# Mixture of experts: gate rows repeated over partitions by a DMA from DRAM, in place of a selection matmul

**Profiler page.** One profiled execution on the slowest core, in us unless ns is written; L12 is line 12 of the kernel. 1 busy time (PEld: TensorE's weight loads), 2 busy tenths in 40 slices (PEclk: granted clock), 3 DMA queues, 4 the chain that ended last, 5 costly groups with the idle time before them and its releaser, 6 DMA issues. The chain is left out here.

```text
span 1167.5 us, 16396 instructions
## 1 busy us (share of the span) xinstructions
PE 830.0 (71%) x5238; PEld 511.0 (44%) x5238; DVE 599.7 (51%) x2123; ACT 375.3 (32%) x591; POOL 197.7 (17%) x321
## 2 busy tenths in 40 slices
PE   4657422655696966874831367788955999999998
PEld 3535301534564643542621045666735444444443
DVE  4544841444564875996293444565645233333333
ACT  3232401322355642002322023343533233333333
POOL 3331600010013125533070000000121000000000
PEclk9859755887796787996966588898975999999999
DMA  4000132111100000000014311110000000000001
GB/s 160 1 1 19 48 121 85 60 58 49 43 4 1 1 1 0 1 0 1 2 40 111 111 72 48 44 47 39 3 2 10 9 14 18 18 19 13 18 18 45
DMA packets 32683, 39.49 MB, mean 34 GB/s; under 512 B 2778, under 2 KB 27994, under 8 KB 30310
## 3 DMA queue, kind: packets, MB, share of 16 engines
q1 hardware_dynamic: 32614, 38.62, 9.9%
HBM read 29.89 MB, written 7.34 MB: 32 GB/s over the span
## 5 line engine op out<-in xcount | busy, mean ns | idle before, releaser
L963 DVE CUSTOM_DVE_ANT_0 AR<-PS,AR 128x256 bf16<-128x256 f32 (+1 forms) x512 | 174.3, 388 | 214.8 <-PE PS L860 212.8
L875 PE MATMUL PS<-AR 128*128 128x256 bf16 (+1 forms) x512 | 128.6, 279 | 114.3 <-DMA AR<-AR 114.3
L1021 ACT ACTIVATE AR<-PS 128x768 f32<-128x768 f32 (+1 forms) x128 | 117.1, 917 | 248.0 <-PE PS L880 247.6
L1781 DVE TENSOR_TENSOR AR<-PS,AR 128x512 f32<-128x512 f32 x128 | 88.5, 692 | 160.3 <-ACT AR L1753 160.3
L860 PE MATMUL PS<-AR 96*128 96x256 bf16 (+1 forms) x512 | 104.9, 293 | 52.4 <-DMA AR<-parts 48.0
L1753 ACT ACTIVATE AR<-PS 128x512 f32<-128x512 f32 (+1 forms) x132 | 78.8, 597 | 180.9 <-PE PS L1810 172.0
L1793 PE MATMUL PS<-AR 128*128 128x512 f32 x256 | 130.9, 591 | 0.5 <-DVE AR L1781 0.5
L1810 PE MATMUL PS<-AR 128*128 128x512 f32 x256 | 130.8, 592 | 0.0
L875 PEld LDWEIGHTS PS<-AR 128*128 128x128 bf16 x512 | 53.0, 104 | 138.0 <-issue 121.8
L880 PE MATMUL PS<-AR 128*128 128x128 bf16 x768 | 83.7, 230 | 0.0
L1810 PEld LDWEIGHTS PS<-AR 128*128 128x128 f32 x256 | 47.9, 188 | 62.3 <-issue 61.5
(11 more groups left out here) (261 smaller groups left out, 1289.8 us busy)
## 6 DMA issues: line engine op xcount, KB each, us to landing
AR<-parts SPq DMA_DIRECT2D x48, 192.0 KB
AR<-parts SPq DMA_DIRECT2D x16, 576.0 KB
parts<-AR SPq DMA_DIRECT2D x16, 384.0 KB, 10.2
VA<-in_ctxT SPq DMA_DIRECT2D x8, 256.0 KB, 2.6
AR<-in_wup SPq DMA_DIRECT2D x32, 64.0 KB, 1.9
AR<-in_wdown SPq DMA_DIRECT2D x32, 64.0 KB, 1.9
W<-in_wts SPq DMA_DIRECT2D x2, 768.0 KB, 10.0
AR<-AR SPq DMA_DIRECT2D x96, 4.0 KB
```

The costliest lines, as they stand in the source:

```text
L875: pe.matmul(bk[:, t * S:t * S + S - q0], KS[:, bass.ds(slot(b) + pos * S + t * P, P)], QS[:, bass.ds(slot(b) + pos * S + q0, S - q0)], sta ...
L963: last = dve.tensor_tensor_reduce(junk[:, 2 * (pos % 4) + t, 0:KEYS[t]], PS[:, pos % 2, t * S:t * S + KEYS[t]], bias[:, t, 0:KEYS[t]], 1.0 ...
L1021: act.activation(PT[:, n % 4, :, 0:NCOL], PS[:, 2 + 2 * (n % 2):4 + 2 * (n % 2), 0:NCOL], ACT.Exp)\
L1781: dve.tensor_tensor(hw[c % 2], PS[:, 6 + c % 2, :], si[c % 2], ALU.mult)\
```

**Timings so far.**

| what | value |
|---|---|
| median of three runs | 1171.53 us |
| span of the profiled execution | 1167.5 us |
| norm, gates and their transposes, 866 to 901 us | 35 us, TensorE busy 15.44, granted clock 0.50 |
| x into the accumulators and shared expert, 901 to 914 us | 13 us, TensorE busy 12.72, granted clock 0.86 |
| the 32 pairs, 914 to 1163 us | 249 us, TensorE busy 248.47, granted clock 1.00 |
| VectorE busy, ScalarE busy in the pairs | 88.54 us, 77.54 us |
| DMA in the pairs | 16 GB/s, engines busy 6% |

**Computes.**

```python
xf = x.reshape(T, D)                       # T = 2048 tokens, D = 128, already normed
shared = jax.nn.silu(xf @ Ws_up) @ Ws_down
aff = xf @ centroids.T
_, idx = jax.lax.top_k(aff + expert_biases, 8)
w = jax.nn.sigmoid(jnp.take_along_axis(aff, idx, axis=1))
w = w / (jnp.sum(w, axis=-1, keepdims=True) + 1e-08)
cw = jnp.zeros((T, E)).at[jnp.arange(T)[:, None], idx].add(w)
h = jax.nn.silu(jnp.einsum('td,edf->etf', xf, W_up))
y = jnp.einsum('etf,efd->etd', h, W_down)
routed = jnp.einsum('etd,te->td', y, cw)
return shared + routed                     # added to x by the caller
```

**Change tried.** The gates stay fp32. They are transposed to expert rows, copied out of PSUM and stored to a DRAM tensor of 64 x 2048. For each pair one DMA reads two rows of it, each 64 times over, into a tile of 128 partitions x 2048 (1 MB), with three such tiles and three buffers for the pair's weights. VectorE multiplies silu's output by a chunk of that tile, from SBUF instead of PSUM. The selection products, the selection matrix and the bf16 split are gone. Both blocks become one, x goes into the accumulators and the shared expert runs on TensorE ahead of the gate transposes, silu writes the shared expert's hidden values straight into the tile of the down product, the up products use four PSUM banks instead of two, and the pairs are unrolled on all engines. The diff is cut to the lines that are added and the main ones that go; of the old second block nothing is repeated, it stands above.

```diff
--- before.py
+++ after.py
@@ -66,7 +66,7 @@
...
-def build(nc, x, ctxT, wts, cols, rows, positions, wup, wdown, scratch, out):
+def build(nc, x, ctxT, wts, cols, rows, positions, wup, wdown, scratch, cwd, out):
...
@@ -1575,31 +1575,67 @@
         def experts(stats):
...
             HT = cut(T)
-            cwT = [cut(T, BF16) for _ in range(2)]
-            SEL = cut(EP // 2 * P, BF16)
+            CWT = cut(T)
+            CB = [cut(T) for _ in range(3)]
+            WU = [cut(P) for _ in range(3)]
+            WD = [cut(P) for _ in range(3)]
+            si = [cut(G) for _ in range(2)]
+            hw = [cut(G) for _ in range(2)]
...
-            cw = [cut(GT * E) for _ in range(2)]
-            rm = [cut(GT * E) for _ in range(2)]
+            cw = [cut(GT * E) for _ in range(NG)]
...
-            EH = E // 2
-            cp = [cut(GT * 2 * 3 * EH, BF16).rearrange("p (t f c) -> p t f c", t=GT, f=2) for _ in range(2)]
-            part = lambda u, a: cp[u][:, :, :, a * EH:(a + 1) * EH]
-            halves = lambda m: m.rearrange("p (t f j) -> p t f j", t=GT, f=2)
+            res = cut(T)
...
-            bankb = lambda u, k: bank(u, k).bitcast(BF16)
-            aff_ = lambda g: bank(g % 2, 1 if g < 2 else 0)[:, 0:GT * E]
+            m_ = lambda s: sem("g_" + s)
+            acc = lambda c: PS[:, c, :]
+            front = lambda g: PS[:, 4 + g % 2, :]
+            affp = lambda g: PS[:, (6, 7, 4, 5)[g], 0:GT * E]
+            shared = lambda c: PS[0:F, (6, 7, 4, 5)[c], :]
+            spread_rows = lambda g: PS[0:E, 4 + g, :]
+            up = lambda c: PS[:, 4 + c % 4, :]
+            LAST = EP - 1
+            def chunk(ap, c):
+                return ap[:, c * G:(c + 1) * G]
+            def count(k, c, add=1):
+                return GT * k + c + 4 + add
...
+                @block.sync
+                def _(sp):
+                    def weights(k, par):
+                        s = bass.ds(k * P, P)
+                        sp.dma_start(WU[par], wup[:, s]).then_inc(m_(f"w{par}"), 16)
+                        sp.dma_start(WD[par], wdown[:, s]).then_inc(m_(f"w{par}"), 16)
+                    def spread(k, par):
+                        sp.dma_start(CB[par], over(cwd[bass.ds(2 * k, 2), :], F, 1)).then_inc(m_(f"cb{par}"), 16)
+                    for k in range(3):
+                        weights(k, k)
+                    for g in range(NG):
+                        sp.wait_ge(n_("cwT"), g + 1)
+                        sp.dma_start(cwd[:, g * G:(g + 1) * G], chunk(CWT, g)[0:E]).then_inc(m_("cw_stored"), 16)
+                    sp.wait_ge(m_("cw_stored"), 16 * NG)
+                    for k in range(3):
+                        spread(k, k)
+                    for k in range(3, EP):
+                        sp.wait_ge(m_("down"), count(k - 3, 3))
+                        weights(k, k % 3)
+                        spread(k, k % 3)
+                    for c in range(NG):
+                        sp.wait_ge(m_("res"), c + 1)
+                        sp.dma_start(out[:, c * G:(c + 1) * G], chunk(res, c)).then_inc(sem("out_stored"), 16)
+                    sp.wait_ge(sem("out_stored"), 16 * NG)
                 @block.vector
                 def _(dve):
...
@@ -1608,14 +1644,13 @@
                     for g in range(NG):
...
-                        dve.tensor_tensor(tiles(aff[u]), tiles(aff_(g)), over(row("eb"), GT),
+                        dve.tensor_tensor(tiles(aff[u]), tiles(affp(g)), over(row("eb"), GT),
...
@@ -1632,199 +1667,100 @@
...
-                        if g >= 2:
-                            dve.wait_ge(n_("c3"), g - 1)
-                        dve.tensor_tensor(tiles(cw[u]), tiles(chosen[u]), over(rsum[u], E, 2), ALU.mult)\
+                        dve.tensor_tensor(tiles(cw[g]), tiles(chosen[u]), over(rsum[u], E, 2), ALU.mult)\
...
-                        dve.wait_ge(n_("cw"), g + 1)
-                        if g >= 2:
-                            dve.wait_ge(n_("cwTp"), g - 1)
-                        dve.tensor_copy(part(u, 0), halves(cw[u])).then_inc(n_("c1"), 1)
-                        dve.wait_ge(n_("c1"), g + 1)
-                        dve.tensor_tensor(halves(rm[u]), halves(cw[u]), part(u, 0), ALU.subtract)\
-                            .then_inc(n_("r1"), 1)
-                @block.gpsimd
-                def _(pool):
-                    pool.memset(SEL, 0.0).then_inc(n_("sel"), 1)
-                    for a in range(3):
-                        pool.wait_ge(n_("sel"), a + 1)
-                        s_ = SEL.rearrange("p (k f m) -> p k f m", f=2, m=F)
-                        pool.affine_select(out=s_, in_=s_, compare_op=ALU.not_equal, fill=1.0, base=-EH * a,
-                                           pattern=[[-2, EP // 2], [-1, 2], [0, F]], channel_multiplier=1)\
-                            .then_inc(n_("sel"), 1)
-                    for g in range(NG):
-                        u = g % 2
-                        pool.wait_ge(n_("r1"), g + 1)
-                        pool.tensor_copy(part(u, 1), halves(rm[u])).then_inc(n_("c2"), 1)
-                        pool.wait_ge(n_("c2"), g + 1)
-                        pool.tensor_tensor(part(u, 2), halves(rm[u]), part(u, 1), ALU.subtract)\
-                            .then_inc(n_("c3"), 1)
+                    for k in range(EP):
+                        dve.wait_ge(m_(f"cb{k % 3}"), 16 * (k // 3 + 1))
+                        for c in range(NG):
+                            dve.wait_ge(m_("si"), count(k, c))
+                            dve.wait_ge(m_("down"), count(k, c, -1))
+                            dve.tensor_tensor(hw[c % 2], chunk(CB[k % 3], c), si[c % 2], ALU.mult)\
+                                .then_inc(m_("hw"), 1)
                 @block.scalar
                 def _(act):
...
                     for g in range(NG):
...
-                        act.activation(HT[:, g * G:(g + 1) * G], bank(g % 2, 0), ACT.Copy).then_inc(n_("hT"), 1)
+                        act.activation(chunk(HT, g), front(g), ACT.Copy).then_inc(n_("hT"), 1)
                     for g in range(NG):
...
-                        act.activation(sg[g], aff_(g), ACT.Sigmoid).then_inc(n_("sg"), 1)
+                        act.activation(sg[g], affp(g), ACT.Sigmoid).then_inc(n_("sg"), 1)
+                    for c in range(NG):
+                        act.wait_ge(m_("up"), c + 1)
+                        if c >= 2:
+                            act.wait_ge(m_("down"), c - 1)
+                        act.activation(hw[c % 2][0:F], shared(c), ACT.Silu).then_inc(m_("si"), 1)
                     for g in range(NG):
...
-                        for a in range(2):
-                            last = act.activation(cwT[a][0:3 * EH, g * G:(g + 1) * G],
-                                                  bankb(g % 2, 2 + a)[0:3 * EH, 0:G], ACT.Copy)
-                        last.then_inc(n_("cwT"), 1)
+                        act.activation(chunk(CWT, g)[0:E], spread_rows(g), ACT.Copy).then_inc(n_("cwT"), 1)
+                    def silu(cnt, c):
+                        act.wait_ge(m_("up"), cnt)
+                        act.activation(si[c % 2], up(c), ACT.Silu).then_inc(m_("si"), 1)
+                    for k in range(EP):
+                        for c in range(NG):
+                            if GT * k + c >= 2:
+                                act.wait_ge(m_("hw"), GT * k + c - 1)
+                            silu(count(k, c), c)
+                    for c in range(NG):
+                        act.wait_ge(m_("down"), count(LAST, c))
+                        act.activation(chunk(res, c), acc(c), ACT.Copy).then_inc(m_("res"), 1)
                 @block.tensor
                 def _(pe):
-                    def affinities(g):
-                        pe.wait_ge(n_("hT"), g + 1)
-                        for t in range(GT):
-                            k = g * GT + t
-                            last = pe.matmul(aff_(g)[:, t * E:(t + 1) * E], HT[:, k * P:(k + 1) * P],
-                                             w("cent"), start=True, stop=True)
-                        last.then_inc(n_("affp"), 1)
+                    def down(cnt, c, lhs, rows_=P):
+                        pe.matmul(acc(c), lhs, hw[c % 2][0:rows_], start=False, stop=True, skip_group_check=True)\
+                            .then_inc(m_("down"), 1)
                     for g in range(NG):
...
-                            last = pe.transpose(bank(g % 2, 0)[:, t * P:(t + 1) * P], hn[g][:, t * D:(t + 1) * D],
+                            last = pe.transpose(front(g)[:, t * P:(t + 1) * P], hn[g][:, t * D:(t + 1) * D],
...
                     for g in range(NG):
-                        affinities(g)
-                    for g in range(NG):
-                        u = g % 2
-                        pe.wait_ge(n_("c3"), g + 1)
-                        if g >= 2:
-                            pe.wait_ge(n_("cwT"), g - 1)
-                        for a in range(2):
```

(91 more changed lines are left out.)

**Outcome.** The edit cost 33.4% of the run time.

The kernel after the change takes 1558.63 us (median of six runs, 1557.99 to 1566.26), the kernel before 1169.76 (six runs, 1168.43 to 1172.87): a ratio of 1.3337, 95% interval 1.3302 to 1.3371. It is a third slower.

The account below looks back on a forecast made before the run. The prediction took TensorE to bound the experts' main loop. About 21 us gained in the loop and 4 us ahead of it sum to 25 us, giving 1147 us, range 1138 to 1159.

Parts of the forecast that it names:

- Issuing it ahead of its use: In the pairs: each repeat of 1 MB is issued a pair ahead, taking about 2.5 us of the pair's 7.1.
- the price of the repeat: In the pairs: 1 MB per pair must come at 150 GB/s; at the start's 416 GB/s it takes about 2.5 us.
- The prediction's way to a slower kernel: In the pairs: repeats from the same 16 KB come at a quarter rate, some 10 us per pair, about 1250 us; slower 0.08.
- The gain in the loop: Experts' main loop: without the selection product each of 128 chunks saves 0.16 us, about 21 us; at most 28.
- the period of a chunk: Main loop: half of chain plus 0.86 us, 1.75 us without the gap, 1.85 with it; 1.78 taken.
- the gap of 0.22 us: Main loop, between silu's end and the gate product: taken as the loop's register work, to shrink when unrolled.
- One term: Main loop: the chain up, silu, gate product, down takes about 2.65 us once the gap shrinks.
- The 3.01 us: Main loop before the change: three fp32 products and two selections from one up product to the next but one's place.
- 1.94 us per chunk: Main loop before the change: TensorE's up, selection and down products per chunk, 248 us for 128 chunks.
- The stretch ahead of the loop: Ahead of the loop: X's copy (5.55 us) and much of the shared products move under the gate selection; 4 us gained net.
- TensorE's wait for the gates to go to DRAM and back: Ahead of the loop: the gates' trip to DRAM and back costs some 7 us with TensorE idle.

**Why the prediction was wrong.**

The prediction forecast 1147 us, a gain of 25; the kernel takes 1558.63, 389 more than before.

**The main cause: the repeats ran on two of the 16 DMA engines.** Each pair's 1 MB went as one transfer, a repeat, whose source is two gate rows, each repeated 64 times. In a stretch in which nothing else moved the DMA share (the mean busy share of the 16 engines) was 12.5%, two sixteenths, at 52 GB/s, so a repeat took 20 us where TensorE needs 7 for the pair. Issuing it ahead of its use, on which the prediction relied, doesn't help when every transfer takes longer than a pair. The gate products waited 412.9 us for it in all, 34.9 of them ahead of the first pair, and the stretch of 31 pairs grew from 240.5 to 627.4 us. Three runs show that the number of source rows is what counts. The same shape of two, filled from 124 other rows of which none is read more than twice, took the same 20.2 us per pair (1558.13 us in all); four source rows repeated 32 times halved it to 10.5 (1255.45 us); one transfer for each gate row, the same rows read as often, took the wait away (1136.04 us).

The Trainium skill states the rule, on the page "DMA: Bandwidth & Descriptors", in the section "Why a DMA increments its semaphore by 16 and not by 1": the engines of a transfer are the largest number up to 16 that divides the outermost size, other than one, of both access patterns; here 2 and 128 give 2. The traces agree: two engines' share with two rows, about four with four (28.8%, weights included), and all 16 with 64 (a share of 1.01 from 904 to 910 us).

**The step that failed** is the price of the repeat: "a repeat takes about 2.5 us of the pair's 7.1". It took the rate of the start of the kernel, 416 GB/s with the DMA share at 1.01, over to a transfer of another shape. In the kernel's code the start's loads have 128 partitions outermost on both sides, and they fill all engines; the rate per engine, 26 GB/s, was the same in both, only the number of engines was not. Nor would the spread alone have given 2.5 us: with all 16 engines at work, one transfer per gate row moved 213 GB/s, about 5 us for a pair's 1 MB, which is still under the 7 that TensorE needs.

**The other side was priced too mildly.** The prediction's way to a slower kernel had the repeats come "at a quarter of that rate", because the same 16 KB of DRAM are read over and over, and gave 1250 us. The rate was an eighth, and reading the same rows had no part in it: other rows gave the same 20.2 us per pair.

**The gain in the loop was near the forecast, once the transfers keep up.** With one transfer for each gate row the kernel took 1136.04 us for 1166.92 of the kernel before beside it, 30.9 gained where 25 was forecast. Its 31 pairs took 218.7 us for 240.5 before, between the first gate products of the first and the last pair:

```profile
904.11 1.29 DVE L1680 TENSOR_TENSOR AR<-AR 128x512 f32<-128x512 f32 x2 [19.84 <-DMA AR<-gates]
...
1122.82 0.69 DVE L1680 TENSOR_TENSOR AR<-AR 128x512 f32<-128x512 f32 x1 [1.10 <-ACT AR L1703]
```

That is 21.8 gained; 21 was forecast for all 32 pairs. The prediction took the period of a chunk as half the sum of 0.86 us and the chain of up product, silu, gate product and down product. Timeline of that chain:

```profile
1049.56 1.02 PE L1760 MATMUL PS<-AR 128*128 128x512 f32 x2
...
1049.59 0.69 DVE L1680 TENSOR_TENSOR AR<-AR 128x512 f32<-128x512 f32 x1 [1.10 <-ACT AR L1703]
1050.34 0.30 PEld L1717 LDWEIGHTS PS<-AR 128*128 128x128 f32 x2 [0.59 <-DVE AR L1680]
1050.42 1.05 PE L1717 MATMUL PS<-AR 128*128 128x512 f32 x2
1050.68 0.60 ACT L1703 ACTIVATE AR<-PS 128x512 f32<-128x512 f32 x1 [1.12 <-PE PS L1760]
...
1051.31 0.69 DVE L1680 TENSOR_TENSOR AR<-AR 128x512 f32<-128x512 f32 x1 [1.02 <-ACT AR L1703]
```

Silu ends at 1051.28 and the gate product starts at 1051.31: the gap of 0.22 us in the loops of before is 0.03 in the unrolled pairs, as the prediction took it. That the unrolling did this is not shown, since the gates also moved from PSUM to SBUF. The down product's weight load waits for the gate product, 0.59 us in the row shown. SyncE issues the expert weights of successive pairs 6.95 us apart (913.82 and 920.77), 1.74 per chunk, where 1.75 was forecast for a vanished gap and 1.78 used. TensorE's own products are 1.72 of it, so the chain costs at most 0.02. One term doesn't follow from its parts: 2.57 us, less the gap of 0.22 and plus 0.2 for the weight load, are 2.55, and the prediction wrote 2.65. The chain measured 2.60, from the up product at 1049.56 to its down product at 1052.16, so the rows behind the term don't give it, and that it came out close is in part luck. The 3.01 us that the prediction reads from one up product to "the next but one's place" end at a down product; its 1.94 us per chunk hold all the same.

**The stretch ahead of the loop gained more than forecast, with the wait larger.** From the norm to the first gate product it took 42.2 us with a transfer for each row (861.87 to 904.11) for 49.7 before, 7.4 gained where 4 was forecast. TensorE's wait for the gates to go to DRAM and back was 11.2 us there, forecast at 7, a figure for which the prediction gave no row; so the rest of the change was worth more than thought. The copy of x and the shared expert moved under the gate selection, and the bf16 split left VectorE, which took 3.46 us from one group of 512 tokens to the next for 4.25; no run separates the two. In the changed kernel itself that stretch grew by 7.6 us, since its first repeat, issued at 901.52, was used at 924.06. A part of the 7.6 is TensorE's clock: with other rows in the same shape the stretch took 51.6 us (863.79 to 915.43) for 57.3, and the products with the expert centroids in it 3.97 us for 6.92.

**What followed from the wait is no cause.** TensorE's granted clock was 0.71 from 940 to 1500 us, a mean between its two levels: after each idle stretch of about 11 us the first products of a pair took 0.85 us a pass (an fp32 product is two) for the usual 0.43. TensorE still stood idle for about 11 us until the next repeat, so this cost nothing there.

**What to carry to other kernels.**

Before a transfer is priced by bytes over a rate seen elsewhere, look at how its shape spreads over the DMA engines: sources of two and four rows, each repeated over many partitions, ran here on two and four engines. Splitting by row, so that the repetition is outermost, put the transfers on all 16; storing each row twice doubled the engines, but at 10.5 us per pair it was still too slow. A DMA that everyone waits for while the DMA share is a small fraction of one is a sign of it; share times 16 is the mean number of engines at work.

**What the runs showed of the hardware that was not expected.**

On all 16 engines, two transfers to 64 partitions each moved 213 GB/s with the share at 1.01 (the 6 us from 904 to 910 in the run with one gate row each), half the 416 of the start. Their packets of 8 KB took 0.62 us, for 0.31 where only two engines worked. Different rows in place of a repeated one hardly changed it (0.60 us). In the windows of that run the stretch stands so:

```profile
904.00:910.00 6.00, 5.15 (x6) 2.19 (x7) 1.93 (x3) 0.60 (x1) 0.00 (x0) 0.50 1.01 213
```

The Trainium skill, page "SBUF — State Buffer", section "Door 1: The DMA port swizzle (why `[64,N]` ≈ `[32,N]`)", says that partitions 0 to 63 reach only half of SBUF's 16 DMA ports. The halved rate agrees with that, but no run kept 16 engines and wrote all 128 partitions in one transfer of repeats, so it stays open. TensorE bound the pairs either way: a DMA share of 74% in the pairs leaves about a quarter of the time.

The same instructions ahead of the pairs ran at different granted clocks in different executions: TensorE's queue up to the transfers is the same in the two runs with two transfers per pair, and its products with the expert centroids, 32 passes in a row, took 6.92 us in one and 3.83 in the other, at a granted clock of 0.50 and 0.74 from 862 to 876 us. With the copy of x behind them (6.17 and 3.79 us) that is 5.5 us of the total, which should not be read as an effect of an edit.
